# A state-space block on eight cores: input projection from split operands from tile 5 on, and another place for GpSimd's first convolution

### What is the reference?

```python
xr, gate = jnp.split(x @ W_in.T, 2, axis=-1)          # x: (128, 128, 512), W_in: (2048, 512)
xr = xr + t_emb[:, None, :]
xc = silu(causal depthwise conv, 4 taps (xr) + b_conv)
xn = layernorm(xc) * ln_g + ln_b
Bm, Cm, dt = jnp.split(xn @ W_xproj.T, 3, axis=-1)
dt = jnp.tanh(dt @ W_dt.T + b_dt) * 0.01
Ad = 1.0 + dt * A
Bd = Bm * jnp.minimum(jnp.linalg.norm(xn, axis=-1, keepdims=True), 1.0)
def step(h, inputs):                                    # one step of 128, state (16, 1024) a sequence
    ad, bd, xt, ct = inputs
    h = jnp.clip(h * ad[:, :, None] + bd[:, :, None] * xt[:, None, :], -10.0, 10.0)
    return (h, jnp.einsum('bd,bdh->bh', ct, h))
y = ys + D * xn
return x + y * jax.nn.silu(gate) @ W_out.T
```

### What does the change do?

For the chunks f = 4 to 7, which tiles 5 to 12 work on, an input product is made as three products of split operands (fp32r). Each quarter of the weights is split in tiles 1 to 4 (ScalarE the high part, GpSimd the low part, into `yt_hi` and `yt_lo`) and stored to a buffer in memory; from tile 5 on the parts come back into a ring of two slots that lies where the plain weights lay. A chunk is loaded into `xt0`, which then takes its low part; `xt1` takes its high part. Apart from that, GpSimd's `convolve(q, f)` moves from behind `low_gate_x` to directly behind `affine`, in tiles 1 to 12.

```diff
+SPLIT = 4
+FIRST_SPLIT_TILE = TPC * SPLIT - 3
@@ load_chunk
-                    sp.wait_ge(*filled("xr", f - 2, 3))
-                sp.dma_start(xt[f % 2][:], xT[f]).then_inc(xt_loaded[f % 2], 16)
+                    sp.wait_ge(*filled("xr", f - 2 if f <= SPLIT else f - 1, 3))
+                b = f % 2 if f < SPLIT else 0
+                sp.dma_start(xt[b][:], xT[f]).then_inc(xt_loaded[b], 16)
+            def store_parts(q):
+                for part, (source, ready) in enumerate(((yt_hi, win_high), (yt_lo, win_low))):
+                    sp.wait_ge(ready, q + 1)
+                    sp.dma_start(win_parts[:, q, part].bitcast(F32), ...).then_inc(parts_stored, 16)
+            def load_ring(T, slot):
...
+                    sp.wait_ge(*filled("xr", *last_part(T, slot)))
+                for part in range(2):
+                    sp.dma_start(ring[:, 2 * slot + part]..., win_parts[:, q, part].bitcast(F32))\
+                        .then_inc(ring_loaded[slot], 16)
@@ SyncE, loop over T
+                if T == FIRST_SPLIT_TILE:
+                    load_ring(T, 1)
+                if FIRST_SPLIT_TILE <= U < QUIET:
+                    load_ring(U, 0)
                 if T > 0 and T % TPC == 0 and T // TPC + 2 < CHUNKS:
                     load_chunk(T // TPC + 2)
                 if U < TILES:
                     stack_first(U)
...
+                if 1 <= T <= KI // 2:
+                    store_parts(T - 1)
+                if FIRST_SPLIT_TILE < U < QUIET:
+                    load_ring(U, 1)
                 if V >= 0:
                     store(V)
@@ TensorE, input_blocks
+                if f >= SPLIT:
+                    high, low = (ring[:, 2 * (q % 2) + i, :, part * P:(part + 1) * P] for i in range(2))
+                    for kd in range(KD):
+                        for w, x in ((high, chunk_hi), (high, chunk_lo), (low, chunk_hi)):
+                            mm = nc.tensor.matmul(wb[bank][:, part * CH:(part + 1) * CH], w[:, kd, :], x[:, kd, :],
+                                                  start=(kd == 0 and w is high and x is chunk_hi), stop=(kd == KD - 1 and w is low))
-                for kd in range(KD):
+                for kd in range(KD if f < SPLIT else 0):
@@ ScalarE
             def copy_yg(h, V):
+                if 1 <= V <= KI // 2 and h == 0:
+                    act.wait_ge(parts_stored, 32 * V)
...
                 scale_taps(q + 1, f)
+                if T % 2 == 0 and SPLIT <= T // 2 + 2 < CHUNKS:
+                    high_chunk(T // 2 + 2)
                 copy_out(V)
                 silu_gate(0, T)
+                if T <= KI // 2:
+                    high_win(T - 1)
@@ GpSimd, loop over T
                 affine(U)
+                convolve(q, f)
                 norm(U)
                 skip_term(U)
                 low_gate_x(T)
-                convolve(q, f)
                 low_part(U)
-                add_residual(V)
+                if T % 2 == 1:
+                    add_residual(V)
+                    if T <= KI // 2:
+                        low_win(T - 1)
                 convolve(q + 1, f)
+                if T % 2 == 0:
+                    if T <= KI // 2:
+                        low_win(T - 1)
+                    add_residual(V)
+                    if SPLIT <= T // 2 + 2 < CHUNKS:
+                        low_chunk(T // 2 + 2)
```

More of the change, by code:

```diff
@@ L74, in chunk_part, with last_part @@
     return T // TPC + 1 + T % TPC, 2 - 2 * (T % TPC)
+def last_part(T, slot):
+    f, q = chunk_part(T - 1)
+    return f, q + slot
 BANK_ORDERS = bank_orders()
@@ L85, in bank_use, with build @@
     raise KeyError(key)
-def build(nc, xT, xgate, xtok, first_consts, w_in, w_gate, consts, g_rows, b_rows, d_rows, w_x3, w_dt, w_out, out):
+def build(nc, xT, xgate, xtok, first_consts, w_in, w_gate, consts, g_rows, b_rows, d_rows, w_x3, w_dt, w_out, win_parts, out):
     with ExitStack() as ctx:
@@ L101, in pieces, with in_place_of @@
             return views
+        def in_place_of(name, raw_name, shape):
+            with nc.sbuf_tensor(raw_name, shape, F32) as raw:
+                pass
+            return raw, sb(name, shape, F32R)
         def psum(name, shape):
@@ L107, in sem @@
             return ctx.enter_context(nc.semaphore(name))
-        win = sb("win", [P, KI // 2, KD, CH])
+        win, ring = in_place_of("ring", "win", [P, KI // 2, KD, CH])
         wg_hi = sb("wg_hi", [P, KD, DI], F32R)
@@ L128, in build @@
         wdt = sb("wdt", [DS, DS])
-        xt = [sb(f"xt{b}", [P, KD, CH]) for b in range(2)]
+        xt, chunk_parts = [], []
+        for b, part in enumerate(("low", "high")):
+            raw, split = in_place_of(f"chunk_{part}", f"xt{b}", [P, KD, CH])
+            xt.append(raw)
+            chunk_parts.append(split)
+        chunk_lo, chunk_hi = chunk_parts
         xg_hi = sb("xg_hi", [P, KD, P], F32R)
@@ L281, in build @@
         res_loaded = sem("res_loaded")
+        win_high = sem("win_high")
+        win_low = sem("win_low")
+        parts_stored = sem("parts_stored")
+        ring_loaded = [sem(f"ring_loaded{slot}") for slot in range(2)]
+        chunk_high = sem("chunk_high")
+        chunk_low = sem("chunk_low")
         stored = sem("stored")
@@ L339, in load_chunk @@
                 elif f > 2:
-                    sp.wait_ge(*filled("xr", f - 2, 3))
-                sp.dma_start(xt[f % 2][:], xT[f]).then_inc(xt_loaded[f % 2], 16)
+                    sp.wait_ge(*filled("xr", f - 2 if f <= SPLIT else f - 1, 3))
[4 more added lines that the diff above has]
+                    sp.wait_ge(ready, q + 1)
+                    sp.dma_start(win_parts[:, q, part].bitcast(F32), source[:].bitcast(F32).rearrange("p k x -> p (k x)")).then_inc(parts_stored, 16)
+            def load_ring(T, slot):
+                f, q = chunk_part(T)
+                q += slot
+                if T == FIRST_SPLIT_TILE:
+                    sp.wait_ge(*filled("xr", SPLIT - 1, 2 * slot + 1))
+                    sp.wait_ge(win_low, 2 * slot + 2)
+                    sp.wait_ge(parts_stored, 32 * (slot + 1))
+                else:
+                    sp.wait_ge(*filled("xr", *last_part(T, slot)))
+                for part in range(2):
+                    sp.dma_start(ring[:, 2 * slot + part].bitcast(F32).rearrange("p k x -> p (k x)"), win_parts[:, q, part].bitcast(F32))\
+                        .then_inc(ring_loaded[slot], 16)
             def load_gate(T):
@@ L346, in load_gate @@
                 else:
-                    sp.wait_ge(*filled("xr", 6, 3))
+                    sp.wait_ge(*filled("xr", CHUNKS - 1, 3))
                     if T >= QUIET + 2:
@@ L471, in input_blocks @@
                     wait_above_zero(pe, *vacant("xr", f, q))
-                    if q in (0, 2):
+                    if q == 0 and f >= SPLIT:
+                        pe.wait_ge(chunk_low, f - SPLIT + 1)
+                    elif q in (0, 2) and f < SPLIT:
                         pe.wait_ge(xt_loaded[f % 2], 16 * (f // 2 + 1))
-                for kd in range(KD):
+                    if f >= SPLIT:
+                        pe.wait_ge(ring_loaded[q % 2], 32 * (2 * (f - SPLIT) + q // 2 + 1))
+                if f >= SPLIT:
+                    high, low = (ring[:, 2 * (q % 2) + i, :, part * P:(part + 1) * P] for i in range(2))
[4 more added lines that the diff above has]
+                for kd in range(KD if f < SPLIT else 0):
                     mm = nc.tensor.matmul(wb[bank][:, part * CH:(part + 1) * CH], win[:, q, kd, part * P:(part + 1) * P],
@@ L951, in copy_coefs, with high_win, high_chunk @@
                 act.sem_inc(bank_free[bank], 1)
+            def high_win(q):
+                act.wait_ge(*filled("ou", q))
+                wait_above_zero(act, parts_stored, 32 * q)
+                nc.scalar.activation(yt_hi[:].rearrange("p k x -> p (k x)"), win[:, q].rearrange("p k x -> p (k x)"), ACT.Copy).then_inc(win_high, 1)
+            def high_chunk(f):
+                act.wait_ge(xt_loaded[0], 16 * (f - SPLIT + 3))
+                nc.scalar.activation(chunk_hi[:], xt[0][:], ACT.Copy).then_inc(chunk_high, 1)
             def high_wo(i):
@@ L1158, in apply_gate, with low_win, low_chunk @@
                     nc.gpsimd.tensor_tensor(dx[V % 2][:, cols], dx[V % 2][:, cols], sg[:, cols], ALU.mult).then_inc(yg_done, 1)
+            def low_win(q):
+                pool.wait_ge(win_high, q + 1)
+                nc.gpsimd.tensor_tensor(yt_lo[:].rearrange("p k x -> p (k x)"), win[:, q].rearrange("p k x -> p (k x)"),
+                                        yt_hi[:].bitcast(F32).rearrange("p k x -> p (k x)"), ALU.subtract).then_inc(win_low, 1)
+            def low_chunk(f):
+                pool.wait_ge(chunk_high, f - SPLIT + 1)
+                nc.gpsimd.tensor_tensor(chunk_lo[:], xt[0][:], chunk_hi[:].bitcast(F32), ALU.subtract).then_inc(chunk_low, 1)
             def low_wo(i):
@@ L1396, in low_yg @@
             def low_yg(h, V):
+                if 1 <= V <= KI // 2 and h == 0:
```

(4 more changed lines are left out.)

### What did one profiled run look like?

One profiled execution on the slowest core, in us unless ns is written; L12 is line 12 of the kernel. 1 busy time (PEld: TensorE's weight loads), 2 busy tenths in 40 slices (PEclk: granted clock), 3 DMA queues, 4 the chain that ended last, 5 costly groups with the idle time before them and its releaser, 6 DMA issues.

```text
span 616.9 us, 10725 instructions; the slowest of 8 cores (612.5 to 616.9 us)
## 1 busy us (share of the span) xinstructions
PE 582.8 (94%) x3520; PEld 357.4 (58%) x3520; DVE 479.3 (78%) x739; ACT 345.5 (56%) x845; POOL 406.2 (66%) x377
## 2 busy tenths in 40 slices
PE   5986799999999999999999999999999999999996
PEld 4863457565665656566565656666565655454543
DVE  2688696877869686886878787786868788999873
ACT  0455748484774849475593838557484846252301
POOL 2738496968586785958677695868679596646200
PEclk9988999999999999999999999999999999999999
DMA  7922321131302312131211212123211312122201
GB/s 193 302 74 76 119 98 41 66 123 57 99 35 78 98 56 79 58 103 71 78 62 62 102 67 88 52 70 103 77 48 65 103 56 99 45 79 83 76 12 51
DMA packets 32551, 50.99 MB, mean 83 GB/s; under 512 B 9440, under 2 KB 11104, under 8 KB 32496
## 3 DMA queue, kind: packets, MB, share of 16 engines
q1 hardware_dynamic: 32496, 50.31, 24.6%
HBM read 20.91 MB, written 4.19 MB: 41 GB/s over the span
## 4 chain that ended last, share of the span: by engine, by line
PE 69%; DVE 9%; issue 8%; ACT 7%; POOL 6%; DMA 1%; SPq 0%; DVEq 0%; ACTq 0%; POOLq 0%
PE py L605 16%; PE wb L645 13%; PE wb L475 12%; PE wb L546 8%; PE px L590 7%; DVE st L1388 5%; POOL dx L1158 4%; ACT cf L948 2%; ACT xn L864 2%; PE py L619 2%; PE wb L519 2%; DMA win<-in_w_in 1%; PE wb L575 1%; PE px L502 1%; PE wb L630 1%
## 5 line engine op out<-in xcount | busy, mean ns | idle before, releaser
L1388 DVE CUSTOM_DVE_ANT_0 st<-px,st,lim 128x1024 f32<-128x1024 f32 x254 | 329.4, 1338 | 69.2 <-PE px L590 68.4
L605 PE MATMUL py<-st,lhc 128*32 128x512 f32 x1024 | 124.8, 605 | 3.3 <-issue 2.7
L475 PE MATMUL wb<-xt,win 128*128 128x256 f32 x416 | 101.0, 391 | 0.0
L1084 POOL TENSOR_TENSOR tap<-tap,later 128x512 f32<-128x512 f32 x78 | 94.1, 1207 | 4.1
L590 PE MATMUL px<-stack,cf 32*128 32x512 f32 x512 | 78.4, 495 | 9.9 <-DVE st L1388 9.1
L475 PEld LDWEIGHTS wb<-xt,win 128*128 128x128 f32 x416 | 76.6, 192 | 16.7 <-issue 7.8
L590 PEld LDWEIGHTS px<-stack,cf 32*128 32x128 f32 x512 | 31.7, 181 | 59.3 <-issue 35.8
L826 ACT ACTIVATE later<-wb,early_consts 128x256 f32<-128x256 f32 x156 | 64.1, 507 | 0.0
L948 ACT ACTIVATE cf<-wb 64x512 fp32r<-64x512 f32 x64 | 37.9, 593 | 46.5 <-PE wb L575 45.4
L605 PEld LDWEIGHTS py<-st,lhc 128*32 128x32 f32 x1024 | 27.2, 110 | 58.5 <-issue 57.4
L546 PE MATMUL wb<-wg_hi,xg_hi 128*128 128x512 f32 x128 | 55.8, 436 | 2.4 <-ACT xn L905 1.5
(11 more groups left out here) (173 smaller groups left out, 1005.7 us busy)
## 6 DMA issues: line engine op xcount, KB each, us to landing
stack<-xhi SPq DMA_DIRECT2D x256, 64.0 KB, 1.9
stack<-xn SPq DMA_DIRECT2D x224, 32.0 KB, 1.8
res<-in_xtok SPq DMA_DIRECT2D x16, 256.0 KB, 2.9
out<-res SPq DMA_DIRECT2D x16, 256.0 KB, 2.3
xt<-in_xT SPq DMA_DIRECT2D x7, 512.0 KB, 4.7
sg<-in_xgate SPq DMA_DIRECT2D x13, 256.0 KB, 2.9
st<-in_w_gate SPq DMA_DIRECT2D x4, 512.0 KB, 12.0
win<-in_w_in SPq DMA_DIRECT2D x3, 512.0 KB, 9.6
```

What stands on the lines that cost most here:

```text
L475: mm = nc.tensor.matmul(wb[bank][:, part * CH:(part + 1) * CH], win[:, q, kd, part * P:(part + 1) * P], xt[f % 2][:, kd, :], start=(kd == ...
L605: mm = nc.tensor.matmul(py[sg_ * QROWS:(sg_ + 1) * QROWS, h * HALF:(h + 1) * HALF], lhc[T % 2][:, sg_, u, :], state(u, s, g)[:, h * HALF:( ...
L1084: nc.gpsimd.tensor_tensor(acc, acc, later[q % 2][tap - 1][:, :, :, 0:n].rearrange("p k n x -> p (k n) x"), ALU.add)\
L1388: nc.vector._custom_dve(ADD_SAT, out=state(u, s, g), in0=px[g][:], in1=before, s0=lim[T % 2][:, 0, col:col + 1], s1=lim[T % 2][:, 1, col:c ...
```

### How fast was the old version?

| | before |
|---|---|
| time, median of 3 | 618.75 us |
| profiled execution: its own time | 618.65 us |
| its span, slowest core | 616.9 us |
| busy: TensorE, weight loads | 582.8 us (94%), 357.4 us |
| busy: VectorE, ScalarE, GpSimd | 479.3, 345.5, 406.2 us |
| granted TensorE clock, core means | 0.986 to 0.994 |
| chain of waits: TensorE, VectorE, ScalarE, GpSimd | 69%, 9%, 7%, 6% |

### Did it help?

Run time went up by 2.6%.

The changed kernel takes 634.22 us (median of 8 runs, 632.72 to 634.92) beside 617.64 us for the kernel before (8 runs, 616.31 to 619.2): 16.6 us more, a ratio of 1.0262 (95% interval 1.0246 to 1.0278).

A forecast was written before the change was run, and what follows sets the result against it. It saw two close limits: TensorE, almost without gaps, and GpSimd's order, which decides when VectorE may go on. From 618.75 us, 9 us for the later norm less 4 us kept of TensorE's saving gave 624 us, range 610 to 632 us.

The forecast's parts named there:

- this step: GpSimd's convolution ahead of the norm: norm 2.4 to 3.5 us later, 0.8 us a tile on the path, 9 us added.
- what TensorE's saving is worth: TensorE's input products, tiles 5 to 12: at most 1.8 us a tile freed, some 15 us in all, 4 us kept.
- the splitting, put at no cost: Splitting of weights and chunks, stores to memory and reloads: on engines and queues with slack, no cost.
- The rival on the faster side: Later norm hides behind earlier VectorE updates; 8 tiles keep 1.4 us each: 608 us; chance of over 0.5% faster 0.27.
- The rival on the slower side: TensorE's weight loads, 0.19 us each, bound the short products; nothing saved, about 628 us; chance of over 0.5% slower 0.55.

### Why the kernel got slower, and where the prediction failed

**The main cause is the convolution's new place.** Moved alone, in the kernel with plain products, it cost 10.8 us (628.77 beside 617.93 us) of the change's 16.6 us; put back alone, it took the changed kernel from 634.22 to 620.71 us. GpSimd used to wait 1.4 to 2.6 us between the affine step and the norm; the convolution put into that gap takes 4.9 us. The norm, ScalarE's row factors and VectorE's expansion of the coefficients follow it one behind the other, and VectorE has the next state updates behind the expansion. VectorE waited 0.3 us for these rows in twelve tiles before, 31.0 us with the whole change and 28.0 us with the convolution moved alone. In that last kernel 15.4 us of waiting ahead of the decays and 7 us ahead of state updates were gone in turn, and the tiles grew by 0.8 us each.

The prediction had this step in mechanism and in sum: the norm 2.4 to 3.5 us later, 0.8 us a tile, 9 us in all against 10.8 us measured. The size is partly luck. It took 2.4 us less 1.66 us of idle time ahead of the decays for all tiles. That fits every second tile, which grew by 0.66 us with the convolution moved alone. In the others the norm came 3.5 us later and only 0.97 us of such idle time was there, so the same subtraction would have given 2.5 us; these tiles grew by 0.95 us, as idle time ahead of later updates took up part of the delay. In them the expansion also took 2.4 us in place of 1.4 us, ending 0.42 us behind GpSimd's product for the skip term in both kernels, a term that the prediction did not have.

**Two steps failed.** The first is what TensorE's saving is worth. The prediction said that three split products take 0.35 us in place of 0.465 us; they take 0.36 us. By the Trainium skill ("FP8 and Floating Point Precision", TensorE Precision Notes), true fp32 takes four passes through the array; the trace agrees, since a plain product of 256 columns takes 0.465 us and a split one about 0.12 us. From that price the prediction had up to 1.8 us a tile freed, where the trace has about 1.25 us, and it counted 4 us in all as kept. Nothing was kept: in tiles 6, 8, 9, 11 and 12 the whole change and the convolution moved alone have the same tile length to 0.12 us, with quite different products. Once the rows from GpSimd set when VectorE may go on, a faster TensorE only waits: its waits for a PSUM bank that ScalarE has still to empty came to 9.4 us, beside 4.2 us with the convolution moved alone. The prediction's own argument (most of the saving "turns into waiting") led there; the 4 us had no row behind them.

**The second, and the larger miss, is the splitting, put at no cost.** The prediction's reason was that the loads fall on a queue with slack; the first of them did not find it. The splitting cost about 5.7 us on the slowest core. There tile 5 took 39.38 us, 3.3 us more than with the convolution moved alone: TensorE waited 2.8 us for the first load of the second of the two slots through which the split weights come back from memory, and from 252 to 258 us its granted clock was 0.72. Tiles 7 and 10 took 1.2 us more each, again with a fall of the clock. Together these 5.7 us and the 10.8 us make 16.5 us; that this meets the 16.6 us so closely is partly luck, as tiles 2 and 4 were 0.9 us longer too and tile 1 was 0.6 us shorter, and the terms come from single cores. The cores differ in just these terms: core 7, with a wait of 1.8 us for that load and a full clock in all these tiles, spanned 625.7 us, as with the convolution moved alone (622.4 to 627.3 us), and the metric takes the slowest core. With that slot loaded some 4 us earlier the wait for it disappeared, but tile 5 stayed at 38.1 us on most cores, and the kernel's 632.85 us is not clearly below 634.2 us; so the wait was seen and its removal was not shown to pay.

**The rival on the faster side** was that the later norm hides and the kernel comes to 608 us. It does not hide, as the 28.0 us of waiting show. Even with the convolution back in its old place the split kernel takes 620.71 us, ratio 1.0054 (1.0038 to 1.0069). On the slowest core tiles 6 to 12 gain 2.5 us in all, and tiles 4 and 5 lose 5.5 us; on core 7, at a full clock, tiles 6 to 12 gain 5.5 us. In that kernel the gate's input, loaded in the same queue as 2 MB of weight parts a tile, arrives up to 2.5 us late for ScalarE on the slowest core. Issuing the output store ahead of the load of weight parts left these tiles as they were (243.9 and 243.7 us for tiles 6 to 12 of one core), so which transfer delays the gate's input is open. The rival on the slower side was that weight loads of 0.19 us bound the short products, so that nothing is saved: three of them would be 0.57 us, and the 0.36 us rules it out. Its outcome, nothing saved, came all the same, by waiting.

The wait is not tied to the norm alone. With the norm taken ahead of the convolution and the rest of the change kept, the kernel took 636.99 us: VectorE's wait fell to 2.1 us, and TensorE waited 18.6 us for the low part of the gate's input, which GpSimd makes later still; its clock fell in more tiles too, which is part of that time.

### What carries over to other kernels?

Before work is put into an engine's idle gap, follow what stands behind the gap to the next engine that has no slack: here 4.9 us went into a gap of 1.4 to 2.6 us, and the rest came out on VectorE and TensorE, less the idle time found on the way. A saving on the busiest engine counts only in tiles where that engine is still what ends the wait; when one part of a change lengthens another chain, price the saving at zero unless a row says otherwise. Traffic that moves work off an engine (here 21 MB more in one queue) needs a row for its first use and for what shares its queue.

### What did the runs show of the hardware?

TensorE's clock fell to the lower of its two levels after short idle times in a loop that had kept it full. In tile 10 of the changed kernel, TensorE idled 1.90 us for ScalarE, and products of 512 columns that had started every 0.23 us then started about 0.43 us apart for some 3 us; the windows view of TensorE (busy us, granted clock, DMA share, GB/s):

```profile
436.00:443.00 7.00, 5.10 (x37) 1.00 0.46 154
443.00:448.00 5.00, 5.00 (x19) 0.66 0.13 48
448.00:453.00 5.00, 5.00 (x35) 1.00 0.18 60
```

Such a fall lengthened the tile by about 1.2 us. It came on six of the eight cores, once or twice among the tiles 7 and 9 to 11, not in the same ones (tile 10 takes 37.9 us on core 0 and 36.7 us on core 1), and on cores 4 and 7 in none of them, though the waits of these tiles are much alike (1.9 us in tile 10 on both core 0 and core 1). What decides between two such tiles is open. With the convolution moved alone, where TensorE's longest wait in the loop was 0.7 us, no tile of any core shows a fall. The Trainium skill ("TensorE: Matmul & The Clock Gate", Part 1) says that "the default state is throttled, and activity releases the throttle", with 1.2 and 2.4 GHz as the two levels; the trace agrees, with starts 0.43 and 0.23 us apart.

VectorE's expansion, a product of two operands of 128x384, kept step with GpSimd's instructions. In all 96 cases (8 cores, 12 tiles) of the kernel before, of the changed kernel and of the convolution moved alone it ended 0.41 to 0.42 us behind the GpSimd product that was running when it began, and so took 1.4 to 2.4 us by where in that product it began. With the norm taken ahead of the convolution it met shorter GpSimd instructions (about 1.2 us each) and took 0.55 to 1.50 us. The state updates, 1.34 us each, are as long in all of these kernels. What the two engines share there, the traces do not show.
